# Triangle attention and triangle multiplication: the first normalisation in halves, another order of staging

### What does this kernel compute?

```python
def _L0_conv_ref(x, mask, ln_gamma, ln_beta, w_bias, wq, wk, wv, wg, bg, wo, bo):
    xn = (x - mu) * jax.lax.rsqrt(var + 1e-05) * ln_gamma + ln_beta      # over the 32 channels
    tri_bias = jnp.einsum('bijc,hc->bhij', xn, w_bias)
    mask_bias = (mask - 1.0)[:, :, None, None, :] * INF
    ...
    scores = jnp.einsum('biqhd,bikhd->bihqk', q, k)
    scores = scores + tri_bias[:, None, :, :, :] + mask_bias
    a = jax.nn.softmax(scores, axis=-1)
    o = jnp.einsum('bihqk,bikhd->biqhd', a, v) * g
    ...

x = x + _L0_conv_ref(_gn(x), ...)    # attention over rows, 4 heads of 32
x = x + _L1_conv_ref(_gn(x), ...)    # triangle multiplication
```

### What does the change do?

In the first layer the six quads are normalised in two halves of three, each with its own inverse root. Each quad is turned into a PSUM bank of its own. The stacking of the first four blocks and the staging of the first u are divided between the queues of SyncE and GpSimd, and the staging stands ahead of the `pair_bias` copies. The input parts of quads 1 to 3 are made behind the low parts of u 0 to 2, those of quads 4 and 5 and the split of `rows_in` behind the first row maximum. The weights of the second layer are turned behind the first u projections. The copy of `bias_lo` is made in two pieces.

```diff
-            return (range(QUADS // 2), range(QUADS // 2, QUADS)) if layer else (range(QUADS),)
+            return range(QUADS // 2), range(QUADS // 2, QUADS)
...
         def turn_bank(q, layer):
-            return TURN_BANKS[q] if layer else 6 + q % 2
+            return TURN_BANKS[q] if layer else q or 6
...
-        IDLE_FIRST = (12, 3, 24, 22, 8, 20, 4)
+        IDLE_FIRST = (12, 3, 8, 10, 8, 20, 4, 11, 7, 8)
...
+        def first_stack(eng, n):
+            eng.wait_ge(parts_ready, FIRST_STACK // 4)
+            for done, at, blocks in ((stacked, 0, 1), (stacked_first, 1, FIRST_STACK - 1)):
+                for k in (n, n + 2):
+                    stack(eng, k, at, blocks, done[n])
+
+        def stage_part(eng, g, t, done):
+            eng.wait_ge(u_lo if t else u_hi, g + 1)
+            for k in (2 * t, 2 * t + 1):
+                eng.dma_start(u_st[k:P:COPIES, g % 2].bitcast(f32).rearrange("c h f k -> c h (f k)"),
+                              u_split[:, g % U_SLOTS, t].bitcast(f32)).then_inc(done, 16)
... (SyncE)
-            sp.wait_ge(parts_ready, FIRST_STACK // 4)
-            stack(0, 1, stacked)
-            stack(1, FIRST_STACK - 1, stacked_first)
-
             sp.wait_ge(zeroed, ZEROED)
+            sp.wait_ge(mask_spread, 32)
+            for g in range(2):
+                stage_mask(g)
+
+            first_stack(sp, 0)
...
+                stage_part(sp, g, 0, staged[g % 2])
+                if g:
+                    stage_part(sp, g, 1, staged[g % 2])
+                else:
                     spread_bias(sp, 0)
... (GpSimd)
+            first_stack(pool, 1)
+            stage_part(pool, 0, 1, staged_first)
             spread_bias(pool, 1)
... (ScalarE)
+            norm_front(0)
+            for q in range(1, QUADS // 2):
+                x_t_copy(q)
             load_table(1, ACT.Exp)
...
+            bias_copy_of(0)
+            bias_copy_of(1)
+            for q in range(QUADS // 2, QUADS):
+                x_t_copy(q)
+                if q < QUADS - 1:
+                    bias_copy_of(q - 1)
             high_part(0)
+            bias_copy_of(QUADS - 2)
+            bias_copy_of(QUADS - 1)
... (VectorE)
-                for part, quads in enumerate(parts(layer)):
+                for part, quads in enumerate(parts()):
...
-                        if not layer and q == PART_AFTER:
-                            part_input(0)
...
                 dve.tensor_scalar(tok[:, 1, at], tok[:, 0, at], 1.0 / C, EPS, ALU.mult, ALU.add).then_inc(var_ready, 1)
+                if not layer and quads[0]:
+                    part_input(0)
                 dve.wait_ge(root_ready, count)
...
-            for b in range(1, QUADS):
-                part_input(b)
...
-            low_part(0)
-            low_part(1)
-            low_part(2)
+            for g in range(3):
+                low_part(g)
+                part_input(g + 1)
...
             minus_max(0)
+            for b in range(4, QUADS):
+                part_input(b)
+            dve.wait_ge(weights2_loaded, WEIGHT2_DMAS)
+            link(dve.tensor_copy(rows_hi[:, :], rows_in[:, :]))
+            split(tri_b[0:2, :], rows_hi[:, :], rows_in[:, :], lo_row[:, 0:1]).then_inc(rows_split, 1)
... (TensorE)
+            for q in range(QUADS // 2):
+                block_transposes(q, 0, x_t_ready)
+            idle_products(0, IDLE_FIRST[9])
+            pe.wait_ge(scales_ready, 1)
+            for q in range(BIAS_AFTER):
+                bias_product(q)
+            idle_products(0, IDLE_FIRST[4])
+            for q in range(QUADS // 2, QUADS):
+                block_transposes(q, 0, x_t_ready)
+                if q < QUADS - 1:
+                    bias_product(q - 1)
+                    idle_products(0, IDLE_FIRST[6])
...
             u_projection(0)
-            pe.wait_ge(stacked_first, 16 * COPIES)
+            bias_product(QUADS - 2)
+            bias_product(QUADS - 1)
+            pe.wait_ge(stacked_first[0], 16 * COPIES // 2)
+            pe.wait_ge(stacked_first[1], 16 * COPIES // 2)
             u_projection(1)
             u_projection(2)
+            second_weights()
+            idle_products(6, IDLE_FIRST[8])
+            pe.wait_ge(prep2_copied, 1)
+            to_groups(slice(0, HD), tri_in[:, :], ident[:, :])
```

More of the change, by code:

```diff
@@ L263, in triangle_kernel @@
         parts_ready = sem("parts_ready")
-        stacked = sem("stacked")
-        stacked_first = sem("stacked_first")
+        stacked = [sem(f"stacked{n}") for n in range(2)]
+        stacked_first = [sem(f"stacked_first{n}") for n in range(2)]
         stacked_more = sem("stacked_more")
@@ L274, in triangle_kernel @@
         u_lo = sem("u_lo")
+        staged_first = sem("staged_first")
         staged = [sem(f"staged{n}") for n in range(2)]
@@ L324, in live, with staged_by, parts @@
             return 0 <= k < PAIRS
[L326 to L332, removed]
-            return (range(QUADS // 2), range(QUADS // 2, QUADS)) if layer else (range(QUADS),)
+        def staged_by(g):
+            return 16 * (STAGED * (g // 2 + 1) - (0 if g % 2 else COPIES // 2))
+        BIAS_AFTER = 2
+        def parts():
+            return range(QUADS // 2), range(QUADS // 2, QUADS)
         def d_bank(q, layer):
@@ L386, in store, with stack @@
                           square[:, at, f, :]).then_inc(stored, 16)
+        def stack(eng, k, at, blocks, done):
+            eng.dma_start(x_stack[k:P:COPIES, :, at:at + blocks, :].bitcast(f32).rearrange("c f b j -> c f (b j)"),
+                          x_parts[:, k % 2, at:at + blocks, :].rearrange("p b j -> p (b j)")).then_inc(done, 16)
+        def first_stack(eng, n):
[8 more added lines that the diff above has]
+                              u_split[:, g % U_SLOTS, t].bitcast(f32)).then_inc(done, 16)
         def spread_bias(eng, n):
@@ L425, in _, with stage_mask @@
                 sp.dma_start(rows_in[:, n * C:(n + 1) * C], row(v).to_broadcast([2, C])).then_inc(weights2_loaded, 16)
[L427 to L431, removed]
+            def stage_mask(g):
+                sp.dma_start(bias_lo[N:N + 2, g % 2].bitcast(f32),
+                             mask_flat[:, g:g + 1, :].to_broadcast([2 * GROUP, H, N])).then_inc(staged[g % 2], 16)
             sp.wait_ge(mask_split, 3)
@@ L435, in _ @@
                 sp.dma_start(mask_flat[t * GROUP:(t + 1) * GROUP], mask_parts[:, t]).then_inc(mask_spread, 16)
-            sp.wait_ge(parts_ready, FIRST_STACK // 4)
-            stack(0, 1, stacked)
-            stack(1, FIRST_STACK - 1, stacked_first)
             sp.wait_ge(zeroed, ZEROED)
+            sp.wait_ge(mask_spread, 32)
+            for g in range(2):
+                stage_mask(g)
+            first_stack(sp, 0)
             def stage(g):
[L445 to L448, removed]
-                    spread_bias(sp, 0)
[L450 to L458, removed]
+                if g >= 2:
+                    stage_mask(g)
+                stage_part(sp, g, 0, staged[g % 2])
+                if g:
+                    stage_part(sp, g, 1, staged[g % 2])
+                else:
+                    spread_bias(sp, 0)
             stage(0)
-            sp.wait_ge(parts_ready, QUADS)
             for g in range(1, BLOCKS):
@@ L467, in _ @@
                     need(sp, stacked_more, 16 * COPIES * (g // 2))
-                    stack(at, 2, stacked_more)
+                    sp.wait_ge(parts_ready, (at + 1) // 4 + 1)
+                    for k in range(COPIES):
+                        stack(sp, k, at, 2, stacked_more)
             for n, quads in enumerate(PIECES):
@@ L517, in step_pool @@
                     pool.wait_ge(u_copied, g - U_EARLY + 1)
-                    pool.wait_ge(staged[(g - U_SLOTS) % 2], 16 * STAGED * uses(g - U_SLOTS))
+                    if g == U_SLOTS:
+                        pool.wait_ge(staged_first, 16 * COPIES // 2)
+                    pool.wait_ge(staged[(g - U_SLOTS) % 2], staged_by(g - U_SLOTS))
                     pool.tensor_copy(u_split[:, g % U_SLOTS, 0], u_full[:, :]).then_inc(u_hi, 1)
@@ L597, in norm_front @@
                                accum_out=stat[:, QUADS + 2:QUADS + 3]).then_inc(chan_squared, 1)
-                act.wait_ge(var_ready, 2 * layer + 1)
+                act.wait_ge(var_ready, 3 * layer + 1)
                 act.activation(stat[:, QUADS + 4:QUADS + 5], stat[:, QUADS + 3:QUADS + 4],
@@ L606, in norm_front @@
                 for q in range(QUADS):
-                    if layer and q == QUADS // 2 + 1:
-                        token_root(parts(1)[0], 4)
+                    if q == QUADS // 2 + 1:
+                        token_root(parts()[0], 3 * layer + 2)
                     act.wait_ge(d_done, QUADS * layer + q + 1)
@@ L612, in norm_front @@
                 if not layer:
-                    for f in range(GROUP):
-                        second_diagonals(f)
+                    x_t_copy(0)
                 if layer:
@@ L618, in norm_front @@
```

(82 more changed lines are left out.)

2 lines of the change are left out of this document (removed).

### Where does the old version spend its time?

One profiled execution on the slowest core, in us unless ns is written; L12 is line 12 of the kernel. 1 busy time (PEld: TensorE's weight loads), 2 busy tenths in 40 slices (PEclk: granted clock), 3 DMA queues, 4 the chain that ended last, 5 costly groups with the idle time before them and its releaser, 6 DMA issues.

```text
span 269.5 us, 7214 instructions
## 1 busy us (share of the span) xinstructions
PE 233.2 (87%) x2570; PEld 192.6 (71%) x2570; DVE 210.7 (78%) x370; ACT 208.6 (77%) x954; POOL 144.2 (53%) x134
## 2 busy tenths in 40 slices
PE   7989956989999999999999999999779799396920
PEld 7979525667788888788888878888669565296920
DVE  4156974379999999999999999998657759959690
ACT  0847752699999999999999999999657755568680
POOL 5500020086777767777776777765300059986181
PEclk9979995599999999999999999999999999955795
DMA  8400046354445564444546543330000000000038
GB/s 135 70 11 0 18 119 242 129 176 168 156 153 177 183 214 157 167 159 141 181 152 218 181 154 131 123 120 2 0 2 0 2 2 1 1 2 0 0 57 120
DMA packets 42383, 27.12 MB, mean 101 GB/s; under 512 B 24372, under 2 KB 42332, under 8 KB 42348
## 3 DMA queue, kind: packets, MB, share of 16 engines
q1 hardware_dynamic: 36436, 25.88, 30.1%
q10 hardware_dynamic: 5784, 0.71, 1.8%
q0 software_dynamic: 128, 0.08, 0.3%
HBM read 1.36 MB, written 1.18 MB: 9 GB/s over the span
## 4 chain that ended last, share of the span: by engine, by line
PE 35%; ACT 32%; DVE 15%; issue 7%; DMA 3%; POOL 2%; SPq 2%; POOLq 1%; ACTq 0%; DVEq 0%
ACT maps L698 25%; PE psum L1245 6%; PE psum L1110 5%; PE psum L1209 3%; PE psum L1256 3%; DVE maps L841 2%; PE psum L1293 2%; SPq L415 2%; PE psum L1298 2%; DVE u_full L982 2%; PE psum L1212 2%; PE psum L1210 2%; ACT shared L596 2%; PE psum L1235 2%; PE psum L1316 2%
## 5 line engine op out<-in xcount | busy, mean ns | idle before, releaser
L698 ACT ACTIVATE maps<-psum,neg_max 96x96 f32<-96x96 f32 x384 | 123.4, 344 | 8.0 <-DVE neg_max L959 6.2
L512 POOL TENSOR_TENSOR maps<-maps,rden 96x768 f32<-96x768 f32 x48 | 70.4, 1467 | 46.3 <-DMA u_st<-u_split 24.0
L698 ACT ACTIVATION_READ_ACCUMULATOR maps<-psum,neg_max 96x1 f32 x384 | 81.1, 211 | 0.0
L975 DVE COPY turned<-psum 96x1024 f32<-96x1024 f32 x48 | 58.5, 1219 | 8.9 <-PE psum L1245 8.9
L959 DVE TENSOR_REDUCE neg_max<-psum 96x8 f32<-96x768 f32 x48 | 45.8, 954 | 8.1 <-PE psum L1212 7.9
L1245 PE MATMUL psum<-ident,maps 96*96 96x96 f32 x384 | 40.1, 247 | 0.7 <-POOL maps L512 0.7
L1209 PE MATMUL psum<-u_st,x_stack 128*96 128x384 f32 x96 | 37.6, 391 | 3.2 <-DMA u_st<-u_split 2.6
L1210 PE MATMUL psum<-bias_hi,ident_r 128*96 128x384 f32 x96 | 33.7, 351 | 0.0
L1212 PE MATMUL psum<-bias_lo,ident_r 128*96 128x384 f32 x96 | 33.7, 351 | 0.0
L1245 PEld LDWEIGHTS psum<-ident,maps 96*96 96x96 f32 x384 | 32.1, 126 | 1.1 <-POOL maps L512 1.0
L1256 PE MATMUL psum<-turned 128*32 128x96 f32 x768 | 25.8, 252 | 0.8 <-DVE turned L975 0.8
(11 more groups left out here) (180 smaller groups left out, 430.3 us busy)
## 6 DMA issues: line engine op xcount, KB each, us to landing
u_st<-u_split SPq DMA_DIRECT2D x96, 192.0 KB
x_stack<-shared SPq DMA_DIRECT2D x40, 96.0 KB, 2.0
maps<-in_x SPq DMA_DIRECT2D x8, 144.0 KB, 3.5
x_stack<-shared SPq DMA_DIRECT2D x4, 144.0 KB, 2.2
out_y<-maps SPq DMA_DIRECT2D x6, 96.0 KB, 3.1
out_y<-maps ACTq DMA_DIRECT2D x6, 96.0 KB, 3.5
bias_lo<-gate_sb SPq DMA_DIRECT2D x24, 12.0 KB
x_stack<-shared SPq DMA_DIRECT2D x4, 48.0 KB, 1.9
```

What stands on the lines that cost most here:

```text
L512: pool.tensor_tensor(at, at, rden[:, rows, :].unsqueeze(3).to_broadcast([N, 2, H, N]), ALU.mult).then_inc(probs_ready, 1)
L698: e = act.activation(probs[:, k % SLOTS, n, h], bank_s[r % 4][0:N, h * N:(h + 1) * N], ACT.Exp, bias=neg_max[:, r % BODY, h:h + 1], accum_ ...
L975: dve.tensor_copy(turned[0:N, j % 2].rearrange("p r x -> p (r x)"), psum[0:N, 2 * BANK:4 * BANK]).then_inc(t_ready, 1)
```

### How long did it take before?

| | before |
|---|---|
| median of 3 runs | 271.28 us (271.27 to 271.37) |
| the profiled execution, its own time | 271.38 us |
| its span in the trace | 269.5 us |
| PE busy | 233.2 us (87%) |
| DVE busy | 210.7 us (78%) |
| ACT busy | 208.6 us (77%) |
| POOL busy | 144.2 us (53%) |
| mean granted TensorE clock | 0.925 |

### What did the forecast say?

The prediction took a chain of VectorE normalisation, stacking, projection and staging transfers, not a busy engine, to bound the kernel up to the first score. Sum: 271.28 - 1.7 + 0.7, about 270.2 us, range 268.9 to 271.7 us.

### Faster or slower?

Faster: a run takes 0.83% less time than it did.

The changed kernel takes 268.81 us (median of 7 runs, 267.37 to 269.77) against 271.27 us for the kernel before on the same chip (7 runs, 270.38 to 272.16). The ratio, which is not the quotient of the two medians, is 0.9917 with a 95% interval of 0.9889 to 0.9946: 0.8% faster. The profiled execution of the changed kernel took 268.32 us, with a span of 266.5 us instead of 269.5 us.

The account below looks back on a forecast made before the run.

Parts of the forecast that it names:

- the terms ahead of the first stacking: First normalisation on VectorE: with three scalings ahead of the other reductions, quad 0's split comes about 1.6 us earlier.
- the gain of the front passes to the end: ScalarE's exponentials run without a gap from the first score, so an earlier score moves the end by nearly as much.
- ScalarE's and TensorE's longer queue takes some of it back: Ahead of the first high part, ScalarE's longer queue leaves about 0.7 us: u ready at 36.4 us, not 37.15.
- the order of the issues as the bigger piece: Staging issued ahead of SyncE's two `pair_bias` copies (2.03 us) starts near 36.5 us and lands by about 42.5 us.
- the bias ends last: Bias copies behind the staging, issued up to about 40.2 us, land at 43.5 us; first score near 44.6 us.
- the rival of the prediction: Bias copies behind staging, half from GpSimd, land 2.5 us later; it ends at 272.1 us; chance of slower 0.17.
- 0.7 us given back at the second row maximum: 2.4 us of added VectorE splits between first and second row maximum delay ScalarE, giving back some 0.7 us.

### Why the direction was right and the size was not

The kernel before took 271.27 us, the changed one 268.81 us (ratio 0.9917, interval 0.9889 to 0.9946). The prediction was 270.2 us with a range of 268.9 to 271.7 us. The direction was right. The gain was 2.46 us where 1.1 us had been forecast, and the median lies 0.09 us under the range; by the ratio, 0.9917 of the 271.28 us from which the prediction started, it is 269.03 us, just inside.

**The main cause.** Two parts of the change together bring the gain: 11 idle products on TensorE that keep its clock up ahead of the centering products, and the normalisation in halves. Within the changed kernel, taking away either takes away all that can be measured. With the idle products alone taken out, the kernel took 271.36 us, 1.0011 of the kernel before (0.9979 to 1.0043), and the first score started at 44.55 us instead of 43.30 us. With the normalisation whole again and TensorE kept busy through the longer wait, it took 272.15 us, 1.0019 of the kernel before (0.9990 to 1.0049), and the first score started at 45.78 us. Seen from the kernel before, the idle products do bring something alone: put into it and nothing else changed, they gave 269.82 us, 0.9958 of it (0.9921 to 0.9994), with the first score at 44.10 us instead of 46.37 us. Without the halves the other edits of the change seem to cost something: with idle products and a whole normalisation in both, the first score of the changed kernel (45.78 us) is 1.68 us later than that of the kernel before (44.10 us).

**Step that failed: the terms ahead of the first stacking.** The prediction left the length of the centering products out of its sum and counted 1.6 us from the halves. The first stacking copy came 3.74 us earlier (31.37 to 27.63 us). Without the idle products it came at 29.28 us and with a whole normalisation at 29.89 us, so in the changed kernel the idle products are worth 1.65 us there and the halves 2.26 us. The first of these terms was missing from the sum, and the second was put too low: 2.09 us are left of the gain at the stacking with the idle products taken out. The missing term could have been read off: in the kernel before the 48 products took 7.15 us with a granted clock down to 0.50, their twins in the second front 5.48 us at 1.00, and the change adds a call of idle products just ahead of them. This is the rule of the Trainium skill, "TensorE: Matmul & The Clock Gate", Part 1: the array's clock is gated by how busy TensorE has lately been, at half or at full rate and nothing between. The traces agree: matmuls of 384 columns follow one another at 0.32 us under a granted clock of 0.50 and at 0.17 to 0.18 us under 1.00.

**The direction was in part luck.** What the prediction added up is the change without the idle products, and that kernel was measured. Its first score started at 44.55 us, where 44.6 us had been forecast, but its time was 1.0011 of the kernel before (0.9979 to 1.0043) and not the 0.996 that 270.2 us stand for. The change as a whole was faster only together with the term that the prediction lacked.

**Step that held in the trace, and is open in the time: the gain of the front passes to the end.** Both ScalarE and TensorE are nearly always busy behind the front (117.1 and 118.5 of the 120 us from 60 to 180 us in the changed kernel). The first exponential came 3.15 us earlier, the second front 3.49 us, the end of the span 3.0 us. In the kernel without the idle products the profiled execution passed on 1.4 of 1.82 us, but the median of its ten runs is no shorter than before.

**Step that held: ScalarE's and TensorE's longer queue takes some of it back.** The prediction kept 0.7 us of 1.6 us at the first high part of u, a loss of 0.9 us. Measured, 3.74 us at the stacking were 3.08 us there (37.15 to 34.07 us), a loss of 0.66 us. In the changed kernel the chain of waits from 27.6 us to the first u runs through TensorE's bias products, turned quads and 16 idle products, and not through the stacking. What it would bring to take these idle products out was not tried.

**Step that failed: the order of the issues as the bigger piece.** The prediction had staging ahead of the bias copies as the larger gain. With the bias copies put back ahead of the staging the kernel took 268.67 us, ratio 0.9916 (0.9875 to 0.9957), as the changed one. The first score even started 0.4 us earlier (42.89 us). Both must land before a score can run, and the one issued second ends last: the bias at 41.9 us, or the staging at 42.75 us.

**Step that held in its kind, by two errors that partly cancel: the bias ends last.** Forecast were bias copies issued up to 40.2 us, landed 3.3 us later at 43.5 us, and a first score at 44.6 us. In the changed kernel they were issued up to 37.48 us, VectorE's wait for them ended 4.5 us later at 41.99 us, and the first score started at 43.30 us. Without the idle products, as the prediction had it, the three times are 39.11, 43.24 and 44.55 us: issued 1.1 us earlier than forecast, 4.1 us to the end of the wait and not 3.3 us. So the rival of the prediction, that the bias copies land later because they queue behind the staging and half of them come from GpSimd, came true in part (0.8 to 1.2 us, where it had 2.5 us), and it did not turn the result. Its reasons are not shown: half of the bias copies come from GpSimd in the kernel before too, and with the bias copies put back ahead of the staging VectorE's wait still ended 4.05 us after the last was issued (36.82 to 40.87 us).

**Step that was slightly mis-sized: 0.7 us given back at the second row maximum.** ScalarE waited 0.53 us there. With the input parts of quads 4 and 5 moved into VectorE's wait of 3.18 us that gap was gone, and the time was 268.92 us, ratio 0.9885 (0.9851 to 0.9919): not to be told from the changed kernel.

What stays open is why the idle products are worth 0.9% with the rest of the change (from 1.0011 to 0.9917) and 0.4% without it. By the ratios' intervals the two may be equal. Open too is why the rest of the change, whose profiled span is 1.4 us shorter than before, shows no gain in the median. One thing that differs between executions is the clock behind the first score: from 50 to 55 us it was 0.51 in the profiled execution of the kernel before, 0.70 in that without the idle products, and 1.00 in that of the changed kernel.

### What carries over to other kernels?

Read the granted clock of the stretch that the chain of waits runs through, before and after a change: a row that takes longer than its twin elsewhere in the same trace is a term of the sum, and a small edit of filler work ahead of it can be worth as much as the reordering that a change is named for. A change that makes an engine wait longer has a second price if that engine is TensorE: here, with a whole normalisation, a wait of 3.23 us on TensorE made the first score 2.53 us later than the same kernel with that wait filled by idle products. A part of a change can bring nothing without another part, so take parts out of the changed kernel and put them alone into the old one. Where two transfers must both land before the next step, swapping their order moves the wait from one to the other.

### What did the runs show of the hardware?

The clock fell late. In the kernel before TensorE was idle for half of the time from 14 to 16 us, and the clock was 1.00 until 17.3 us, so the price was paid by the products behind the gap, not by those around it. The same kernel did not always come out alike: 26 runs of the kernel before spread from 268.22 to 272.57 us, with mean granted clocks of 0.938 in the shortest and 0.913 in the longest. The order is not strict: in another session a run with 0.938 took 271.09 us. The Trainium skill, "TensorE: Matmul & The Clock Gate", Part 1, says that the phase at which the chip looks at TensorE's activity is not tied to the kernel's start and so differs from run to run; the spread fits that, but no run here isolates it.

In the changed kernel the 48 KB stacking copies took longer to land when GpSimd issued them (2.9 us) than when SyncE did (1.9 us); for the 144 KB copies behind them it was the other way round (3.3 us against 3.9 us). The Trainium skill, "DMA: Bandwidth & Descriptors", section "SWDGE vs HWDGE vs iDMA", says that GpSimd's descriptors are computed by software and SyncE's by hardware that is faster to set up; the 48 KB copies agree in the direction, the 144 KB copies do not. The DMA issues of the changed kernel from 27 to 37 us (tiles, queue, count, size of one, median us from issue to landing):

```profile
x_stack<-shared SPq DMA_DIRECT2D x2, 144.0 KB, 3.9
x_stack<-shared POOLq DMA_DIRECT2D x2, 144.0 KB, 3.3
x_stack<-shared SPq DMA_DIRECT2D x2, 48.0 KB, 1.9
x_stack<-shared POOLq DMA_DIRECT2D x2, 48.0 KB, 2.9
```

The same view of the kernel before, where SyncE issues all four:

```profile
x_stack<-shared SPq DMA_DIRECT2D x4, 144.0 KB, 2.2
```

SyncE's 144 KB copies took 3.9 us where they had taken 2.2 us, with copies from both queues in flight at once. That this is the reason was not tried by itself.
